# Adding the experts' results to x by accumulating transfers instead of VectorE additions

## The chip, the cores and the metric

The kernel runs on one core of a Trainium2 chip. The metric is the device time of one execution in microseconds. Before the change it is 1534.05 us, the median of three executions (1532.72 to 1534.25). A profile was taken of one further execution of the same kernel, and its own time was 1531.6 us.

## The reference, cut to what matters

x holds 4 sequences of 1024 tokens of 128 features, all float32. Six layers each add their result to x. The order is: token mixing, attention, token mixing, mixture of experts, a linear recurrence, mixture of experts. What the change touches is the routed half of the mixture of experts, which occurs twice with the same weights:

```python
logits = xf @ gate_w.T                       # xf: layernormed x, 4096 tokens x 128
probs = softmax(logits)
topw, topi = top_k(probs, 2)                 # two of eight experts for each token
topw = topw / (topw.sum(-1) + 1e-20)
routed = sum over experts e of  _ffn(xf, e) * comb[:, e]   # comb holds topw at topi, else 0
x = x + 0.5 * (shared + routed)
```

So each token has two results, one for each of its choices, which are scaled by their weights and are both added to x.

## The kernel before, in words

x lives in SBUF all the time as `k.x`, 128 partitions by 32 tiles by 128 features: tile n, partition p holds token 128 n + p. A sequence is 8 tiles (`TB`), a chunk is 4 (`TC`). The kernel is a row of stages, each a `Block` with one program per engine, and all engines meet at the end of each stage. Within a stage each engine works in the order in which its program is written, and semaphores tie the engines together.

An expert stage (`routed_stage`) first runs the shared expert and the routing. GpSimd scatters each normalized token twice to DRAM (`slots`), once for each choice, sorted by expert, with an extra column that holds the row of `results` where the result is to go (`m["rows"]`, filled from the constant `target`, line 1306). Then a loop of 72 steps (`SLOT_TILES`), each over a tile of 128 rows of one expert, loads the rows (SP, line 1187), transposes them, computes gate, up, silu, product and down, and scales the result on VectorE into one of 12 buffers `y` (line 1366). GpSimd scatters the 128 results of 512 bytes to `results` in DRAM (`store`, line 1588), and at the end waits until all stores have landed (line 1593).

`target` (lines 1066 and 1075) numbers the rows of `results` as 2 * token + choice, so the two results of a token are neighbours. When all stores have landed, SP issues four fetches of 1 MB (`Pairs.fetch`, line 1612), one for each sequence, to the SBUF space `pairs`, which is the same space as the rows that the routing had scattered. SP's program of the stage ends with their issue, and the transfers go on while the next stage opens. After the first expert stage there is also a short stage in between that clears semaphores (`recycle_stage`).

The first expert stage is followed by the recurrence (`recurrence_stage`). VectorE there does for each sequence `join(b)`: wait for the fetch, add the first results, wait for that addition's semaphore, add the second ones (lines 1616 and 1618), take the sums for the norm with `bn_stats` (8 instructions, line 1701) and the variance (`Factors.variance`, lines 98 to 103). `finish(b)` (lines 114 and 115) follows when ScalarE has taken the root (line 108). The order on VectorE is join 0, join 1, finish 0, finish 1, then join 2, and join 3 behind the first scan (line 1722). ScalarE works on norms (line 213), copies (line 1772) and drives (line 1776) of chunks, and its roots of sequences 2 and 3 stand in that order, so that they wait for the variance. GpSimd has no program in this stage.

The second expert stage is followed by `output_stage`: VectorE adds the two results for each chunk of 4 tiles (lines 1616 and 1618), and SP stores the chunk, 256 KB, to the output (line 1633), 8 in all.

Of the kernel before, what the change touches and what calls it, by code (L numbers as in the profile page):

```python
# [14 lines left out]
ALU = mybir.AluOpType  # L15
# [4 lines left out]
P = 128  # L20
D = 128
B, T = 4, 1024
NT = B * T // P
TB = T // P
CH = 512
TC = CH // P
CHUNKS = NT // TC
# [3 lines left out]
class Core:  # L31


    def __init__(self, nc, ctx):
        self.nc, self.ctx = nc, ctx
        self.stage, self.used = "", []
# [168 lines left out]
def chunk_tiles(n):  # L205
    return slice(n * TC, (n + 1) * TC)
# [414 lines left out]
class Attended:  # L621
# [46 lines left out]
    def add(self, k, dve, n, out):  # L668
        tokens = k.x[:, chunk_tiles(n), :]
        return dve.tensor_tensor(tokens, out.rearrange("p (j d) -> p j d", d=D), tokens, ALU.add)  # L670
# [376 lines left out]
CHOICES = 2  # L1047


SLOT_TILES = CHOICES * NT + E  # L1050
SLOTS = SLOT_TILES * P
ROW = D + 2
# [8 lines left out]
def moe_constants():  # L1061

    def wide(v):
        return np.broadcast_to(np.asarray(v, np.float32), (P, *np.shape(v)))

    token = np.arange(NT)[None, :] * P + np.arange(P)[:, None]
    return {
        "rank": wide(np.broadcast_to(E - np.arange(E), (NT, E))),
        "before": np.triu(np.ones((P, P), np.float32), 1),
        "ones": np.ones((P, P), np.float32),  # L1070
        "runs": wide(np.broadcast_to(np.arange(GT + 1) > 0, (E, GT + 1))),
        "regions": wide(REGION * np.arange(E)[:, None]),
        "tile_starts": wide(np.broadcast_to(P * np.arange(NT), (E, NT))),
        "slot_tile": wide(np.broadcast_to(np.arange(SLOT_TILES)[:, None], (SLOT_TILES, E))),
        "target": np.stack([token * CHOICES + c for c in range(CHOICES)], 1).astype(np.float32),
    }


# [37 lines left out]
def routed_stage(k, w, m, slots, results, split, scattered):  # L1116
# [5 lines left out]
    DEPTH = 12  # L1122
    r = {n: k.sem(n) for n in ("xn_ready turned xt_ready logits_ready copied shifted_ready exp_ready chosen counted "
                               "counts_read dve_link slots_ready table_ready upper_ready parted").split()}
    s = k.sems("gate_ready silu_done hidden_done down_done added")
    x = k.sems("ex_turned ex_upper_ready ex_xt_ready ex_gate_ready ex_silu_done ex_hidden_done ex_hidden_turned "
               "ex_ht_ready ex_down_done ex_scaled")
    loaded, stored = ([k.sem(f"{n}{j}") for j in range(DEPTH)] for n in ("loaded", "stored"))
    pool_passed = k.sem("pool_passed")
    Q = len(HID)  # L1130
    with ExitStack() as ctx:
# [4 lines left out]
        found, tiles, tiles_to = (k.sb(n, [P, E, 1], ctx=ctx) for n in ("found", "tiles", "tiles_to"))  # L1136
# [4 lines left out]
        rows = [k.sb(f"rows{j}", [P, ROW], ctx=ctx) for j in range(DEPTH)]  # L1141
# [12 lines left out]
        block = ctx.enter_context(nc.Block())  # L1154
# [19 lines left out]
        @block.sync  # L1174
        def _(sp):
            start(sp, [*s.values(), *x.values(), *loaded])
            sp.wait_ge(r["table_ready"], 1)
            sp.wait_ge(scattered, 16 * CHOICES * NT)

            def load(n, j):  # L1180
                if within(n):
                    row = nc.values_load(
                        m["address"][0:1, ds(n, 1)], engines=[mybir.EngineType.SP], min_val=0, max_val=E * REGION,
                        skip_runtime_bounds_check_because="routed_stage takes the minimum with E * REGION")

                    after(sp, x["ex_scaled"], n - DEPTH + 1)
                    sp.dma_start(rows[j][:, :], slots[ds(row, P), :]).then_inc(loaded[j], 16)

            steps(sp, load, 0)
            for q in range(DEPTH):  # L1190
                sp.wait_ge(stored[q], 16 * (SLOT_TILES // DEPTH))
            k.pairs.fetch(sp, results)

        @block.vector
        def _(dve):
# [374 lines left out]
        @block.gpsimd  # L1570
        def _(pool):

            pool.wait_ge(k.filled, FILLED)
            for g in range(GROUPS):
                for c in range(CHOICES):
                    pool.wait_ge(r["slots_ready"], g * CHOICES + c + 1)
                    if c:
                        pool.wait_ge(r["copied"], g + 1)
                    for n in range(g * GT, (g + 1) * GT):
                        pool.indirect_dma_start(slots[:, :], bass.IndirectOffsetOnAxis(m["slot"][c][:, n:n + 1], 0),  # L1580
                                                m["rows"][c][:, n, :], None).then_inc(scattered, 16)

            def store(n, j):
                if within(n):
                    pool.wait_ge(x["ex_scaled"], nth(n + 1))

                    pool.sem_inc(pool_passed, 1)
                    pool.indirect_dma_start(results[:, :], bass.IndirectOffsetOnAxis(index[j][:, :], 0), y[j][:, :], None,  # L1588
                                            bounds_check=B * T * CHOICES - 1, oob_is_err=False).then_inc(stored[j], 16)

            steps(pool, store, 0)
            for q in range(DEPTH):
                pool.wait_ge(stored[q], 16 * (SLOT_TILES // DEPTH))


class Pairs:

    def __init__(self, k):  # L1600
        self.space = k.sb("pairs", [P, CHOICES * NT * ROW])
        self.rows = [self.space[:, c * NT * ROW:(c + 1) * NT * ROW].rearrange("p (n f) -> p n f", f=ROW) for c in range(CHOICES)]
        self.both = self.space[:, 0:NT * CHOICES * D].rearrange("p (n f) -> p n f", f=CHOICES * D)

    def begin(self, k, name):
        self.fetched = [k.nc.alloc_semaphore(name=f"{name}_fetched{b}") for b in range(B)]

    def fetch(self, sp, results):
        pairs = results.rearrange("(n p c) d -> p n (c d)", p=P, c=CHOICES)
        for b in range(B):  # L1610
            tiles = slice(b * TB, (b + 1) * TB)
            sp.dma_start(self.both[:, tiles, :], pairs[:, tiles, :]).then_inc(self.fetched[b], 16)

    def add(self, k, dve, tiles, half_added):

        dve.tensor_tensor(k.x[:, tiles, :], k.x[:, tiles, :], self.both[:, tiles, 0:D], ALU.add).then_inc(*half_added[0:2])
        dve.wait_ge(half_added[0], half_added[2])
        return dve.tensor_tensor(k.x[:, tiles, :], k.x[:, tiles, :], self.both[:, tiles, D:2 * D], ALU.add)


def output_stage(k, results, out):

    nc = k.nc
    paired, added, stored = k.sem("paired"), k.sem("added"), k.sem("stored")
    with ExitStack() as ctx:
        block = ctx.enter_context(nc.Block())

        @block.sync
        def _(sp):
            out_tiles = out.rearrange("b (t p) d -> p (b t) d", p=P)  # L1630
            for n in range(CHUNKS):
                sp.wait_ge(added, n + 1)
                sp.dma_start(out_tiles[:, chunk_tiles(n), :], k.x[:, chunk_tiles(n), :]).then_inc(stored, 16)
            sp.wait_ge(stored, 16 * CHUNKS)

        @block.vector
        def _(dve):
            for n in range(CHUNKS):
                dve.wait_ge(k.pairs.fetched[n // 2], 16)
                k.pairs.add(k, dve, chunk_tiles(n), (paired, 1, n + 1)).then_inc(added, 1)  # L1640


def mixture(k, stage, name, w, slots, results, split):


    scattered = k.sem(name + "_scattered")
    if split:
        k.pairs = Pairs(k)
    k.pairs.begin(k, name)
    with ExitStack() as ctx:  # L1650
        m = {"rows": k.pairs.rows,
             "xt": k.sb(name + "_xt", [P, B * T], ctx=ctx),
             "slot": [k.sb(f"{name}_slot{c}", [P, NT], U32, ctx) for c in range(CHOICES)],
             "address": k.sb(name + "_address", [P, SLOT_TILES], U32, ctx),
             "expert": k.sb(name + "_expert", [P, SLOT_TILES], U32, ctx)}
        stage(name, routed_stage, w, m, k.regions.rows[0 if split else 1], results, split, scattered)
    if split:
        stage(name + "_recycle", recycle_stage)


def recurrence_stage(k, w, results):
# [1 line left out]

    nc = k.nc
    s = {n: k.sem(n) for n in ("xn_ready turned xt_ready input_ready driven scanned out_ready added exp_ready "
                               "consts paired joined normable").split()}
    own, factors = Factors(k, "_own"), Factors(k)
    XT = 3
    with ExitStack() as ctx:
# [9 lines left out]
        block = ctx.enter_context(nc.Block())  # L1679

        def sequence(b):
            return slice(b * TB, (b + 1) * TB)

        @block.vector
        def _(dve):

# [7 lines left out]

            def join(b):

                dve.wait_ge(k.pairs.fetched[b], 16)
                k.pairs.add(k, dve, sequence(b), (s["paired"], 1, b + 1)).then_inc(s["joined"], 1)
                dve.wait_ge(s["joined"], b + 1)
                for j in range(b * TB, (b + 1) * TB):  # L1700
                    last = dve.bn_stats(k.stats[:, j, :], k.x[:, j, :])
                own.variance(dve, last, sequence(b), b)
# [173 lines left out]
```

## Time and profile before

| | |
|---|---|
| median of three executions | 1534.05 us |
| the profiled execution, its own time | 1531.6 us |
| its span, first to last instruction | 1529.8 us |
| TensorE busy | 1327.0 us, 87% |
| VectorE busy | 1092.8 us, 71% |
| ScalarE busy | 893.8 us, 58% |
| GpSimd busy | 316.3 us, 21% |
| mean granted TensorE clock | 0.932 of full speed |
| DMA over the span | 128.54 MB, mean 84 GB/s |

The shares are those of the whole span; a stage can be far from them. In the rows further down, times are microseconds from the start of the span unless marked otherwise, and L1616 is line 1616 of the kernel. PE is TensorE, DVE is VectorE, ACT is ScalarE, POOL is GpSimd, and SPq is SP's queue, which issues transfers. The names of tiles in the profile begin with the stage in which a tile was allocated: `mix_pairs` is the space `pairs`.

### The profile page before, as it was taken

The page shows a single profiled execution, that of the slowest core. Times are in us where ns is not written, and L with a number is a line of the kernel's source. Part 1 is how long each engine was busy: PE and PEld are TensorE (multiplying, and loading weights), DVE is VectorE, ACT ScalarE, POOL GpSimd, SP SyncE. Part 2 cuts the span into 40 slices and gives each one's busy share as a digit, 9 for nine tenths or more (in the row PEclk, how much of TensorE's full clock was granted, in tenths as well). Part 3 has the DMA queues.
Part 4 walks back from the last instruction along what each step waited for, and adds up shares of the span by engine and source line. Part 5 has one row for each costly group of instructions (what it writes and reads, how often), then busy time and mean ns, then how long its engine had stood idle before and what let it go on. Part 6 is the DMA issues. An engine that isn't in the chain of part 4 may idle for free. (4 is left out here: it accounts for less than half of the span.)

```text
span 1529.8 us, 30099 instructions
## 1 busy us (share of the span) xinstructions
PE 1327.0 (87%) x8000; PEld 776.4 (51%) x8001; DVE 1092.8 (71%) x2023; ACT 893.8 (58%) x2013; POOL 316.3 (21%) x335
## 2 busy tenths in 40 slices
PE   3687999999999999999998468969996569879993
PEld 2432333333333333333333255559996356579993
DVE  4869899999999899999972376745553766535554
ACT  5420788888888888888876454425453533334551
POOL 1250000000000000000000115744443007734442
PEclk9895999999999999999999688989998679989997
DMA  6954232323332333222210001122222101122225
GB/s 217 345 154 142 82 85 76 94 89 94 102 94 94 100 103 103 71 87 91 84 52 4 16 1 35 53 59 63 59 61 86 48 2 51 52 63 60 60 55 174
DMA packets 77638, 128.54 MB, mean 84 GB/s; under 512 B 17002, under 2 KB 54512, under 8 KB 75912
## 3 DMA queue, kind: packets, MB, share of 16 engines
q1 hardware_dynamic: 68864, 110.76, 24.3%
q0 software_dynamic: 8704, 16.93, 3.4%
q8 instruction: 34, 0.56, 0.2%
q14 instruction: 36, 0.29, 0.1%
HBM read 65.75 MB, written 62.40 MB: 84 GB/s over the span
## 5 line engine op out<-in xcount | busy, mean ns | idle before, releaser
L922 DVE TENSOR_REDUCE attend_maxima<-attend_s 128x1 f32<-128x1024 f32 x512 | 601.8, 1220 | 62.7 <-PE attend_s L816 59.8
L987 ACT ACTIVATE attend_weights<-attend_st 128x512 f32<-128x512 f32 x1024 | 531.9, 599 | 129.8 <-PE attend_st L841 126.8
L841 PE MATMUL attend_st<-mix_q,mix_k 64*128 64x512 f32 x1024 | 370.5, 448 | 3.2 <-ACT attend_weights L987 2.0
L841 PEld LDWEIGHTS attend_st<-mix_q,mix_k 64*128 64x128 f32 x1024 | 169.1, 185 | 325.9 <-ACT attend_weights L987 295.1
L816 PE MATMUL attend_s<-mix_k,mix_q 64*128 64x512 f32 x1024 | 311.6, 465 | 16.4 <-DVE attend_maxima L922 10.7
L853 PE MATMUL attend_pv<-attend_weights,attend_v 128*32 128x512 f32 x2048 | 273.6, 606 | 1.7
L1588 POOL DMA_INDIRECT results<-moe_y,moe_index x144 | 141.3, 982 | 186.9 <-DVE moe_y L1366 180.7
L1349 DVE TENSOR_TENSOR moe_hidden<-moe_silu,moe_up 128x352 f32<-128x352 f32 x144 | 75.1, 521 | 125.0 <-ACT moe_silu L1554 123.3
L1554 ACT ACTIVATE moe_silu<-moe_gate 128x352 f32<-128x352 f32 x144 | 66.9, 464 | 148.5 <-PE moe_up L1459 148.5
L816 PEld LDWEIGHTS attend_s<-mix_k,mix_q 64*128 64x128 f32 x1024 | 126.8, 191 | 48.2 <-DVE attend_maxima L922 31.9
L797 POOL COPY attend_v<-mix_values 128x256 f32 (+1 forms) x16 | 6.4, 400 | 606.7 <-PE attend_pv L853 605.4
L1482 PE MATMUL moe_down<-w_down,moe_ht 128*128 (+1 forms) x864 | 120.9, 276 | 0.1
L1482 PEld LDWEIGHTS moe_down<-w_down,moe_ht 128*128 128x128 f32 (+1 forms) x864 | 107.7, 191 | 1.2 <-issue 0.5
L1580 POOL DMA_INDIRECT regions<-mix_pairs,recur_moe_slot x64 | 61.7, 965 | 106.0 <-DVE recur_moe_slot L1276 87.7
L853 PEld LDWEIGHTS attend_pv<-attend_weights,attend_v 128*32 128x32 f32 x2048 | 40.8, 108 | 65.7 <-issue 35.1
L1580 POOL DMA_INDIRECT regions<-mix_pairs,mix_moe_slot x64 | 62.7, 979 | 55.5 <-DVE mix_moe_slot L1276 37.2
L1470 PE MATMUL moe_ht<-ident,moe_hidden 128*128 128x128 f32 (+1 forms) x432 | 71.2, 273 | 3.3 <-issue 2.5
L1356 DVE TENSOR_TENSOR moe_xt_lower<-moe_turn,moe_xt_upper 128x128 fp32r<-128x128 f32 x144 | 42.0, 292 | 39.6 <-ACT moe_xt_upper L1566 33.3
L1515 ACT ACTIVATE moe_sh_silu<-moe_gate 128x512 f32<-128x512 f32 (+1 forms) x48 | 28.6, 596 | 59.0 <-PE moe_up L1401 58.9
L1206 DVE TENSOR_TENSOR moe_sh_hidden<-moe_sh_silu,moe_up 128x512 f32<-128x512 f32 (+1 forms) x48 | 32.9, 685 | 37.9 <-ACT moe_sh_silu L1515 37.5
L1455 PE MATMUL moe_gate<-mix_upper_gate,moe_xt_upper 128*128 x144 | 59.8, 415 | 0.1
L1560 ACT ACTIVATE moe_ht<-moe_ht 128x256 f32<-128x256 f32 x144 | 54.5, 379 | 5.4 <-PE moe_ht L1470 5.3
(207 smaller groups left out, 1817.3 us busy)
## 6 DMA issues: line engine op xcount, KB each, us to landing
regions<-filler SPq DMA_DIRECT2D x58, 585.0 KB, 4.8
mix_q<-query_halves SPq DMA_DIRECT2D x64, 256.0 KB
moe_rows<-regions SPq DMA_DIRECT2D x144, 65.0 KB, 1.8
mix_q<-query_halves SPq DMA_DIRECT2D x128, 64.0 KB
mix_pairs<-results SPq DMA_DIRECT2D x8, 1024.0 KB, 8.5
query_halves<-mix_q_parts SPq DMA_DIRECT2D x16, 256.0 KB, 4.2
mix_k<-key_halves SPq DMA_DIRECT2D x64, 64.0 KB
attended_sums<-attend_o_sb SPq DMA_DIRECT2D x128, 18.0 KB
```

Of the source, the lines that this page charges most:

```text
L816: last = pe.matmul(into[:, side * CH:(side + 1) * CH], q1[n % 2][rows, half, head(r), t * P:(t + 1) * P], k1[n % 2][rows, :], start=True, ...
L841: pe.matmul(st_ps[m % BANKS][:, :], k2[n % 2][rows, kt * P:(kt + 1) * P], q2[n % 2][rows, half, g, :], start=True, stop=True).then_inc(s[" ...
L853: last = pe.matmul(pv_ps[head(r) * 32:(head(r) + 1) * 32, :], v2[n % 2][:, kt, :], weights[kt % 2][:, r, :], start=(kt == 0), stop=(kt == ...
L922: dve.reduce_max(maxima[:, half, r % 2, r // 2, t:t + 1], s1_ps[m % 2][:, :], AX.X)\
L987: act.activation(weights[kt % 2][:, r, :], st_ps[(kt * 4 + r) % BANKS][:, :], ACT.Exp, scale=SCALE)\
L1349: dve.tensor_tensor(hidden[j % 2][:, :], silu[j % 2][:, :], up_ps[j % 2][:, 0:F], ALU.mult)\
L1455: pe.matmul(out[j % 2][:, 0:F], xt_upper[j][:, :], upper, start=True, stop=False)
L1470: last = pe.transpose(ex_ht_ps[0:width, h, :], hidden[(j - 1) % 2][:, first:first + width], k.ident[:, :])
L1482: last = pe.matmul(down_ps[j % 2][:, 0:D], ht[j % 2][0:width, h, :], w["down"][0:width, ds(e, 1), h, :].rearrange("p a f -> p (a f)"), sta ...
L1554: act.activation(silu[j % 2][:, :], gate_ps[j % 2][:, 0:F], ACT.Silu).then_inc(x["ex_silu_done"], 1)
L1580: pool.indirect_dma_start(slots[:, :], bass.IndirectOffsetOnAxis(m["slot"][c][:, n:n + 1], 0), m["rows"][c][:, n, :], None).then_inc(scatt ...
L1588: pool.indirect_dma_start(results[:, :], bass.IndirectOffsetOnAxis(index[j][:, :], 0), y[j][:, :], None, bounds_check=B * T * CHOICES - 1, ...
```

## The change

The constant numbers the rows of `results` by partition: choice c of the token in tile n and partition p goes to row c * 4096 + 32 p + n. Thus each choice has its own half of `results`, and within it each partition's 32 results stand one behind another, as in `k.x`; one sequence's are 4 KB in a row for each partition.

The space `pairs` and the class `Pairs` go. In their place `Joins.join(k, pool, c)` issues four transfers on GpSimd, one for each sequence, 512 KB each, which add choice c's results in DRAM to `k.x` in SBUF (`accum_op=ALU.add`). Choice 0 is issued at the end of `routed_stage`, behind the wait for all stores. Choice 1 is issued at the start of the following stage, each transfer behind a wait for choice 0's transfer of the same sequence. In the recurrence, `join(b)` on VectorE only waits for choice 1's transfer and takes the sums. In `output_stage` VectorE has no program, and SP stores whole sequences of 512 KB, four in all, each behind a wait for choice 1's transfer. The rows that the routing scatters get buffers of their own that last for the stage.

```diff
-    token = np.arange(NT)[None, :] * P + np.arange(P)[:, None]
+    result_row = np.arange(P)[:, None] * NT + np.arange(NT)[None, :]
...
-        "target": np.stack([token * CHOICES + c for c in range(CHOICES)], 1).astype(np.float32),
+        "target": np.stack([result_row + c * B * T for c in range(CHOICES)], 1).astype(np.float32),
...
             steps(sp, load, 0)
-            for q in range(DEPTH):
-                sp.wait_ge(stored[q], 16 * (SLOT_TILES // DEPTH))
-            k.pairs.fetch(sp, results)
...
             steps(pool, store, 0)
             for q in range(DEPTH):
                 pool.wait_ge(stored[q], 16 * (SLOT_TILES // DEPTH))
+            k.joins.join(k, pool, 0)
...
+class Joins:
+    def __init__(self, k, name, results):
+        self.results = results.rearrange("(c p n) d -> c p (n d)", c=CHOICES, p=P)
+        self.joined = [[k.nc.alloc_semaphore(name=f"{name}_joined{c}{b}") for b in range(B)] for c in range(CHOICES)]
+
+    def join(self, k, pool, c):
+        for b in range(B):
+            if c:
+                pool.wait_ge(self.joined[c - 1][b], 16)
+            pool.dma_start(k.x[:, b * TB:(b + 1) * TB, :].rearrange("p n d -> p (n d)"),
+                           self.results[c, :, b * TB * D:(b + 1) * TB * D], accum_op=ALU.add).then_inc(self.joined[c][b], 16)
...
 def output_stage(k, results, out):
+        @block.gpsimd
+        def _(pool):
+            k.joins.join(k, pool, 1)
...
-            for n in range(CHUNKS):
-                sp.wait_ge(added, n + 1)
-                sp.dma_start(out_tiles[:, chunk_tiles(n), :], k.x[:, chunk_tiles(n), :]).then_inc(stored, 16)
-            sp.wait_ge(stored, 16 * CHUNKS)
-
-        @block.vector
-        def _(dve):
-            for n in range(CHUNKS):
-                dve.wait_ge(k.pairs.fetched[n // 2], 16)
-                k.pairs.add(k, dve, chunk_tiles(n), (paired, 1, n + 1)).then_inc(added, 1)
+            for b in range(B):
+                tiles = slice(b * TB, (b + 1) * TB)
+                sp.wait_ge(k.joins.joined[1][b], 16)
+                sp.dma_start(out_tiles[:, tiles, :], k.x[:, tiles, :]).then_inc(stored, 16)
+            sp.wait_ge(stored, 16 * B)
...
-        m = {"rows": k.pairs.rows,
+        m = {"rows": [k.sb(f"{name}_rows{c}", [P, NT, ROW], ctx=ctx) for c in range(CHOICES)],
...
 def recurrence_stage(k, w, results):
+        @block.gpsimd
+        def _(pool):
+            k.joins.join(k, pool, 1)
...
             def join(b):
 
-                dve.wait_ge(k.pairs.fetched[b], 16)
-                k.pairs.add(k, dve, sequence(b), (s["paired"], 1, b + 1)).then_inc(s["joined"], 1)
-                dve.wait_ge(s["joined"], b + 1)
+                dve.wait_ge(k.joins.joined[1][b], 16)
                 for j in range(b * TB, (b + 1) * TB):
                     last = dve.bn_stats(k.stats[:, j, :], k.x[:, j, :])
```

## Rows read from the trace of the kernel before

**Rows 1.** The page's part 1: busy time, share and instructions by engine.
```profile
span 1529.8 us, 30099 instructions
PE 1327.0 (87%) x8000; PEld 776.4 (51%) x8001; DVE 1092.8 (71%) x2023; ACT 893.8 (58%) x2013; POOL 316.3 (21%) x335
```

**Rows 2.** The chain of waits, 1498 to 1530: start, length, what.
```profile
1506.44 2.12 DMA results<-moe_y,moe_index
...
1511.37 12.08 DMA mix_pairs<-results
1523.47 0.70 DVE x L1616
...
1525.53 0.69 DVE x L1618
```

**Rows 3.** Tile pairs: durations ns min/median/max, first and last start, forms.
```profile
L1616 DVE TENSOR_TENSOR x<-x,mix_pairs x12: 684/692/1226, 1186.1 to 1524.8; 128x512 f32<-128x512 f32 x8, 128x1024 f32<-128x1024 f32 x4
L1618 DVE TENSOR_TENSOR x<-x,mix_pairs x12: 691/692/1226, 1187.4 to 1525.5; 128x512 f32<-128x512 f32 x8, 128x1024 f32<-128x1024 f32 x4
```

**Rows 4.** Timeline: one of 144 stores, and SP's four last fetches.
```profile
1498.08 0.98 POOL L1588 DMA_INDIRECT results<-moe_y,moe_index  x1 [1.09 <-DVE moe_y L1366]
...
1508.65 5.83 SPq L1612 DMA_DIRECT2D mix_pairs<-results  x4
```

**Rows 5.** Stretches of the end: engines' busy us, granted clock, DMA share, GB/s.
```profile
1511.00:1514.00 3.00, 0.00 (x0) 0.00 (x0) 0.00 (x0) 0.00 (x0) 0.00 (x0) 0.50 1.02 353
...
1517.00:1520.00 3.00, 0.00 (x0) 0.00 (x0) 2.90 (x6) 0.00 (x0) 0.00 (x0) 0.50 1.10 349
...
1523.00:1526.00 3.00, 0.00 (x0) 0.00 (x0) 2.72 (x5) 0.00 (x0) 0.00 (x0) 0.50 1.15 346
```

**Rows 6.** The DMA page of 1508.6 to 1530, in slices of 0.535 us.
```profile
GB/s 0 0 40 86 289 392 381 373 274 339 366 364 360 346 348 348 350 345 352 350 343 352 346 348 348 342 336 348 346 346 344 347 345 345 348 345 347 179 4 0
DMA packets 8384, 6.29 MB, mean 294 GB/s; under 512 B 192, under 2 KB 8384, under 8 KB 8384
```

**Rows 7.** Timeline of the recurrence's start: start, length, instruction, idle before and releaser.
```profile
1176.87 6.16 SPq L1612 DMA_DIRECT2D mix_pairs<-results  x4
1183.96 1.28 ACT L1758 ACT_TABLE_LOAD   x1 [11.92 <-PEq L136]
...
1186.09 1.23 DVE L1616 TENSOR_TENSOR x<-x,mix_pairs 128x1024 f32<-128x1024 f32 x1
...
1193.53 1.64 DVE L1701 BATCH_NORM_STATS2 stats<-x 128x6 f32<-128x128 f32 x8
...
1196.43 3.19 ACT L213 ACTIVATE recur_xn<-x,shift,rstd 128x128 f32<-128x128 f32 x8
...
1197.03 1.23 DVE L1616 TENSOR_TENSOR x<-x,mix_pairs 128x1024 f32<-128x1024 f32 x1
...
1202.08 0.30 ACT L108 ACTIVATE root<-var,eps 128x8 f32<-128x8 f32 x1 [1.98 <-DVE var L103]
...
1205.09 1.22 DVE L1722 TENSOR_TENSOR_SCAN recur_state<-recur_decay,recur_drive 128x512 f32<-128x512 f32 x1 [3.05 <-ACT recur_drive L1776]
...
1209.28 1.65 DVE L1701 BATCH_NORM_STATS2 stats<-x 128x6 f32<-128x128 f32 x8
...
1211.80 0.30 ACT L108 ACTIVATE root<-var,eps 128x8 f32<-128x8 f32 x1 [6.74 <-DVE var L103]
```

**Rows 8.** Timeline of GpSimd's scatters of the second routing, one of 64.
```profile
1262.24 0.96 POOL L1580 DMA_INDIRECT regions<-mix_pairs,recur_moe_slot  x1 [0.30 <-issue]
```

**Rows 9.** The fills' issues, then three stretches with a full DMA.
```profile
regions<-filler SPq DMA_DIRECT2D x58, 585.0 KB, 4.8
...
45.00:50.00 5.00, 4.17 (x27) 3.13 (x26) 4.86 (x12) 3.06 (x7) 1.04 (x1) 1.00 1.02 404
55.00:60.00 5.00, 0.69 (x7) 0.50 (x5) 4.79 (x16) 1.09 (x1) 0.00 (x0) 0.81 1.03 409
...
70.00:80.00 10.00, 8.32 (x33) 3.84 (x32) 9.74 (x11) 1.95 (x8) 7.61 (x5) 1.00 0.91 190
```

More of the change, by code:

```diff
@@ L1593, in _ @@
                 pool.wait_ge(stored[q], 16 * (SLOT_TILES // DEPTH))
[L1596 to L1609, printed above, removed]
-        for b in range(B):
[L1611 to L1618, printed above, removed]
+            k.joins.join(k, pool, 0)
[4 more added lines that the diff above has]
+    def join(self, k, pool, c):
+        for b in range(B):
+            if c:
+                pool.wait_ge(self.joined[c - 1][b], 16)
+            pool.dma_start(k.x[:, b * TB:(b + 1) * TB, :].rearrange("p n d -> p (n d)"),
+                           self.results[c, :, b * TB * D:(b + 1) * TB * D], accum_op=ALU.add).then_inc(self.joined[c][b], 16)
 def output_stage(k, results, out):
     nc = k.nc
-    paired, added, stored = k.sem("paired"), k.sem("added"), k.sem("stored")
+    stored = k.sem("stored")
     with ExitStack() as ctx:
         block = ctx.enter_context(nc.Block())
+        @block.gpsimd
+        def _(pool):
+            k.joins.join(k, pool, 1)
         @block.sync
@@ L1630, in _ @@
             out_tiles = out.rearrange("b (t p) d -> p (b t) d", p=P)
-            for n in range(CHUNKS):
-                sp.wait_ge(added, n + 1)
-                sp.dma_start(out_tiles[:, chunk_tiles(n), :], k.x[:, chunk_tiles(n), :]).then_inc(stored, 16)
-            sp.wait_ge(stored, 16 * CHUNKS)
-        @block.vector
-        def _(dve):
-            for n in range(CHUNKS):
-                dve.wait_ge(k.pairs.fetched[n // 2], 16)
-                k.pairs.add(k, dve, chunk_tiles(n), (paired, 1, n + 1)).then_inc(added, 1)
+            for b in range(B):
[3 more added lines that the diff above has]
+            sp.wait_ge(stored, 16 * B)
 def mixture(k, stage, name, w, slots, results, split):
     scattered = k.sem(name + "_scattered")
-    if split:
-        k.pairs = Pairs(k)
-    k.pairs.begin(k, name)
+    k.joins = Joins(k, name, results)
     with ExitStack() as ctx:
-        m = {"rows": k.pairs.rows,
+        m = {"rows": [k.sb(f"{name}_rows{c}", [P, NT, ROW], ctx=ctx) for c in range(CHOICES)],
              "xt": k.sb(name + "_xt", [P, B * T], ctx=ctx),
@@ L1665, in recurrence_stage @@
     s = {n: k.sem(n) for n in ("xn_ready turned xt_ready input_ready driven scanned out_ready added exp_ready "
-                               "consts paired joined normable").split()}
+                               "consts normable").split()}
     own, factors = Factors(k, "_own"), Factors(k)
```

## The prediction
> **What bounds the kernel now.** I began with the page's shares [rows 1]: TensorE is busy 87% of a 1529.8 us span and VectorE 71%. The sum over the run says little here, because the edited code stands in two short stretches where TensorE is nearly empty: the step from the first expert stage into the recurrence, and the last 21 us, from SP's first fetch at 1508.65 on. So I went to the chain of waits of the end [rows 2]. There the reader sees the last scatter of results land (issued at 1506.44, 2.12 us), then the fetch of the results (12.08 us on the fourth one), and behind it two pairs of additions of 0.7 us each; the span ends 3.6 us after the last of them. The group of additions [rows 3] shows 24 of them: 8 of 1.23 us over 128x1024 at the recurrence's start, 16 of 0.69 us at the end.
>
> Next came SP's issues, the stretches of the end and the DMA's own page of the same stretch [rows 4 to 6]. From 1511 to 1526 the DMA share is 1.02 to 1.15 at 345 to 356 GB/s: all 16 engines are full. The traffic is 6.29 MB, 4.19 of fetched results and 2.10 of output. VectorE is as busy as 2.9 of 3 us, but the additions run beside a full DMA, and only the last 2.7 us stand behind it. The end is bound by transfers.
>
> The recurrence's start is bound otherwise [rows 7]. The fetches are issued at 1176.87 and their issue takes SP 6.16 us; the stage opens at 1183.96. The first sequence's rows are there before VectorE gets to them (the additions start at 1186.09 with no wait), and VectorE works without a gap up to 1196.7. ScalarE waits for it three times: the first norm starts at 1196.43, then 1.98 us and 6.74 us of waiting for the variances of sequences 2 and 3. VectorE bounds this stretch, and 2.5 us of additions stand in each `join`.
>
> **Parts with no price.** The numbers put into `target` change where a result goes, not how many are stored: 144 scatters of one instruction each. Consecutive partitions of one tile of tokens go from 1 KB apart to 16 KB apart, which may make each scatter land later; ScalarE, VectorE and TensorE set the 2.07 us step of the loop (0.98 + 1.09 [rows 4]), 12 buffers deep, so the cover is some 20 us, and only the last scatter's landing (2.12 us [rows 2]) is on the path. If it took half as long again, each end of an expert stage would lose 1 us. The buffers for the rows move from a permanent space to the stage's own, without an instruction. VectorE loses 24 additions. SP loses eight issues at the ends of the expert stages and GpSimd gains sixteen: four at each end of an expert stage behind its existing wait for all stores, and four in each following stage behind one wait per sequence. Nothing else is queued on GpSimd in the recurrence until the scatters of the second expert stage, some 75 us later.
>
> **Price of an issue on GpSimd.** Direct transfers by GpSimd are nowhere in the trace. Its scatters come every 1.26 us when nothing holds them (0.96 plus 0.30) [rows 8]. I take 1.26; four are 5.0 us against SP's 6.16 [rows 7] and 5.83 [rows 4], so the barrier after them comes 1 us sooner, at most. Were it 2 us, four would be 8 and the stage would open 2 us later, but that decides only if the transfers are faster than that.
>
> **Price of an accumulating transfer.** This is the term that decides, and the trace has no such transfer. One moves 512 KB out of `results` onto x. Bounds from rows: written as a plain copy with long packets it goes at 404 to 409 GB/s (the fills, 585 KB over 128 partitions, 4.7 KB a packet [rows 9]), that is 1.30 us. But x has to be read too before it can be written, so each engine reads 8 KB for each 4 KB that it writes; with the engines already at a share of 1.02 in plain copies nothing is left beside which to hide that, and 1.05 MB at 404 GB/s are 2.60 us. At the 350 GB/s of today's 1 KB packets [rows 5] it would be 3.0 us. The far end is the slowest full stretch, 190 GB/s at a share of 0.91 [rows 9]: 5.5 us. I take 2.60 us, a count of reads at the rate of the row with the nearest packet size. Eight are 20.8 us of full DMA, against 12 us for today's four fetches.
>
> The Trainium skill bears on this in a sentence of its own: "Collectives: The Full Stack", section "The bandwidth ceiling: the fold count and why AG ≠ RS ≠ AR", says that the adding in the DMA engine is not what costs, that a reduce needs two reads through one read ring, and that it so reaches half of a copy's rate. No row here shows it; by that rule one transfer would be twice 1.30 us, while by a rule of bytes delivered it would be 1.30, and the end would not lengthen.
>
> **The end, added up.** The last scatter has landed at 1508.6, as now. GpSimd's first transfer moves data 1.3 us after its issue (SP's fetch of 1508.65 shows its first bytes in the slice that starts at 1509.7 [rows 6]; I add 0.2). GpSimd issues the fourth by 1513.7, the stage opens at about 1514.3, sequence 0 of the first choice has landed by then (1508.7 + 1.3 + 2.6 + 0.9 = 1513.5), so the second choice's transfers queue behind the first's without a gap. The output of 2.10 MB takes 6.0 us at 347 GB/s, 1.5 for each sequence; three of its four transfers mix with the accumulating ones. So the last accumulation lands at 1508.7 + 1.3 + 20.8 + 4.5 + 0.9 = 1536.2, where 0.9 is the time from the last bytes to the end (the last slices of [rows 6]). The last output then takes 3.6 us as now (the last addition starts at 1525.53 and ends at 1526.2 [rows 2]) plus 0.75 for being 512 KB and not 256: 4.4. End at 1540.6 against 1529.8: **+10.8 us**. VectorE's 2.7 us behind the DMA are gone, and are in this sum.
>
> **The recurrence, added up.** Data move from 1176.9 + 1.3. The sixth transfer (second choice, sequence 1) lands at 1178.2 + 15.6 + 0.9 = 1194.7, the seventh at 1197.3, the eighth at 1199.9. Before, sequence 1's sums started at 1193.53 and the norm at 1196.43, 2.9 later; now the norm starts at 1197.6, **1.2 later**. ScalarE, when it did not wait, would have come to the root of sequence 2 at 1202.08 - 1.98 = 1200.1; now 1201.3. VectorE, without additions, has that variance 2.5 us after it starts the sums (as sequence 3's now, 1209.28 to 1211.80 [rows 7]), and it starts them at 1197.03 + 1.2 = 1198.2: 1200.7, in time. So here we are **0.8 ahead**. The scan moves from 1205.09 to 1204.3, and sequence 3's sums, which stood behind two additions at 1209.28, start at 1205.96: **3.3 ahead**, and all of it passes to ScalarE, whose 6.74 us of waiting ended on this variance. What is late next is ScalarE and TensorE in turn, at their present pace. TensorE has the same work there and begins it about 1 us later; I cost its clock at nothing, within 1 us.
>
> Sum: +10.8 - 3.3 = **+7.5 us**. The profiled execution took 1531.6 us, 1.8 more than its span, so this is 1539.1 by its own time; the median of the runs shown is 1534.05, 2.45 above the profiled one, and the change on it gives **1541.5 us**.
>
> **Rivals.** First, one mechanism that ends on the other side: the read of x runs beside the read of results, at no cost, so a transfer is 1.30 us. For it: share and GB/s rise and fall together in the copies, so one count of bytes is all that I can see, and SBUF may answer on a path that HBM does not use. Against: the same engines must do both. At the end the DMA would have 10.4 + 6.0 us of work and finish at 1510 + 16.4, with about 2 us of gaps and landing: 1528.5, or -1.3. At the recurrence, the stage opens at 1182.8, after four issues of 1.26 us and the barriers, transfer six is issued 1.3 us later and lands at 1187.6, the norm would start at 1190.5 (5.9 sooner), the root of sequence 2 would go 7.9 sooner and that of sequence 3 10.4 sooner. Together -11.7: **1522.4 us**. It decides from the point where a transfer costs under 2.0 us: at 1.95 the end is +5.6 and the recurrence about -7, so near no change.
>
> Second, a slower adder: each engine takes its second read only when the first is in, or adds more slowly than it copies. For it: a wait for a reply in each 4 KB has no row against it. Against: nothing shows it either, and copies keep their queue full. At 4.0 us a transfer the end is +22 (the added 1.4 eight times) and the recurrence turns to +5, as its norm starts 9.6 later and two additions are regained: +27, **1561 us**. At 5.5 us it would be +34 and +16, **1584 us**.
>
> Third, the forecast's mechanism at the lower rate of 3.0 us: +14.0 at the end, and the norm of the recurrence starts 3.6 later, of which sequence 2 regains 2.0 and sequence 3 another 2.5: -0.9. **1547 us**. It belongs to the forecast's own case.
>
> **How the numbers follow.** Forecast's case, 2.4 to 3.3 us a transfer: 0.53, own range 1538 to 1550. Hidden read, under 2.0: 0.18. Between the two, 2.0 to 2.4: 0.05. Slower adder: 0.24, two thirds of it below 1566. The range 1527 to 1566 leaves out some 0.2: the fast end of the first rival and the tail of the second. A measurement of this kernel can tell 0.2%, 3 us, from no change. Faster by more: most of the first rival, 0.17. Within: 0.05. Slower: 0.78.
>
> **What would show it.** In the stretches of the end, the DMA should be full from 1510 to 1536 with no additions on VectorE, and each accumulating transfer after the first should land 2.6 us behind the one before. In the recurrence the batch sums of sequence 1 should start at about 1194.7, ScalarE's waits for the variances should be gone for sequence 2 and near 4 us for sequence 3, and the second expert stage should start 3 us sooner than before. The forecast is wrong if transfers land 1.3 us apart, if the stores of the expert loop show ScalarE or VectorE waiting for a buffer, or if the four issues of GpSimd take more than 6 us.

## The result and the profile after

The kernel after takes 1554.31 us (median of four executions, 1553.22 to 1555.67), the one before 1533.67, measured beside it: ratio 1.0137, 95% interval 1.0125 to 1.0149. The profiled execution took 1553.92 us with a span of 1552.1. Forecast were 1541.5 us with a range that ended at 1566. The direction was right; the change cost 20.6 us and not 7.5, and one step of the sum is why.

The busy times moved as the edit says, and show nothing of it. From the page of the kernel after, against [rows 1]:

```profile
span 1552.1 us, 30065 instructions
PE 1325.5 (85%) x8000; PEld 775.4 (50%) x8001; DVE 1072.5 (69%) x1999; ACT 893.4 (58%) x2013; POOL 330.6 (21%) x351
```

VectorE lost 24 instructions and 20 us, GpSimd gained 16. The time is in the gaps. The timeline of the kernel after around the start of the recurrence (start, length, instruction, idle before it and its releaser), against [rows 7]:

```profile
1175.02 0.98 POOL L1585 DMA_INDIRECT results<-moe_y,moe_index  x1 [0.30 <-issue]
1177.77 3.60 POOL L1607 DMA_DIRECT2D x<-results  x4 [1.76 <-DMA results<-moe_y,moe_index]
1195.01 1.28 ACT L1747 ACT_TABLE_LOAD   x1 [22.61 <-PEq L136]
...
1195.41 3.52 POOL L1607 DMA_DIRECT2D x<-results  x4 [14.04 <-SPq L1656]
...
1201.02 1.65 DVE L1690 BATCH_NORM_STATS2 stats<-x 128x6 f32<-128x128 f32 x8 [3.92 <-DMA x<-results]
...
1206.57 3.19 ACT L213 ACTIVATE recur_xn<-x,shift,rstd 128x128 f32<-128x128 f32 x8
...
1210.14 0.29 ACT L108 ACTIVATE root<-var,eps 128x8 f32<-128x8 f32 x1
...
1217.46 0.30 ACT L108 ACTIVATE root<-var,eps 128x8 f32<-128x8 f32 x1 [4.23 <-DVE var L103]
```

The first choice's four transfers are issued at 1177.77 and take GpSimd 3.6 us. Then no engine starts anything until 1195.0. The stage opened 9.3 us after the issue of the last store in the kernel before (1174.66 to 1183.96); now it is 20.0. Here is what the DMA did meanwhile, in stretches of the kernel after (busy us of the five engines, granted clock, DMA share, GB/s), against [rows 5]:

```profile
1179.00:1190.00 11.00, 0.00 (x0) 0.00 (x0) 0.00 (x0) 0.00 (x0) 2.37 (x3) 0.50 1.01 185
1190.00:1195.00 5.00, 0.00 (x0) 0.00 (x0) 0.00 (x0) 0.00 (x0) 0.00 (x0) 0.50 0.06 11
...
1516.50:1527.00 10.50, 0.00 (x0) 0.00 (x0) 0.00 (x0) 0.00 (x0) 2.41 (x3) 0.50 1.00 185
1527.00:1533.00 6.00, 0.00 (x0) 0.00 (x0) 0.00 (x0) 0.00 (x0) 0.51 (x1) 0.50 0.13 26
...
1543.00:1552.10 9.10, 0.00 (x0) 0.00 (x0) 0.00 (x0) 0.00 (x0) 0.00 (x0) 0.50 0.99 271
```

Full for 11 us at 185 GB/s, then idle, twice. The transfers of the first choice were over before the next stage opened. At the end the same (timeline, against [rows 4]):

```profile
1512.62 0.98 POOL L1585 DMA_INDIRECT results<-moe_y,moe_index  x1 [0.30 <-issue]
1515.32 3.60 POOL L1607 DMA_DIRECT2D x<-results  x4 [1.71 <-DMA results<-moe_y,moe_index]
1532.49 3.47 POOL L1607 DMA_DIRECT2D x<-results  x4 [13.57 <-PEq L1615]
```

From the issue of the first choice to that of the second it is 17.6 us in one place and 17.2 in the other. SP's fetches before, which were in flight too when their stage ended, never held one back.

### The profile page after: what moved, and what is told of

Same layout as the page of the kernel before. It is cut to its first block and busy times, and to the rows that moved or that the text cites. A ratio compares the mean times of both kernels' runs of the same rounds, so it can differ in the third digit from the quotient of the medians.

```text
span 1552.1 us, 30065 instructions
## 1 busy us (share of the span) xinstructions
PE 1325.5 (85%) x8000; PEld 775.4 (50%) x8001; DVE 1072.5 (69%) x1999; ACT 893.4 (58%) x2013; POOL 330.6 (21%) x351
## 5 line engine op out<-in xcount | busy, mean ns | idle before, releaser
L1551 ACT ACTIVATE moe_silu<-moe_gate 128x352 f32<-128x352 f32 x144 | 66.7, 463 | 148.8 <-PE moe_up L1456 148.8
L1577 POOL DMA_INDIRECT regions<-recur_moe_rows,recur_moe_slot x64 | 61.8, 965 | 88.4 <-DVE recur_moe_slot L1273 70.1
L1577 POOL DMA_INDIRECT regions<-mix_moe_rows,mix_moe_slot x64 | 62.8, 981 | 55.1 <-DVE mix_moe_slot L1273 36.8
```

What stands on the lines that cost most here:

```text
L1551: act.activation(silu[j % 2][:, :], gate_ps[j % 2][:, 0:F], ACT.Silu).then_inc(x["ex_silu_done"], 1)
```

## The experiments

For a common measure I took two lengths from the timelines of the profiled executions: A, from the issue of the last store of the first expert stage to the first norm of the second one, and B, from the last store of the second to the end of the span. Before: A = 1241.33 - 1174.66 = 66.7 and B = 1529.8 - 1506.44 = 23.4 us. Medians of unlike runs differ by a microsecond or so through the rest of the kernel; A and B leave that out. Each ratio is against executions of the kernel before that ran beside the run in question (medians 1532.9 to 1533.7), so it can differ a little from the quotient of two medians of this table.

| kernel | A | B | median, us | ratio to before, 95% |
|---|---|---|---|---|
| before | 66.7 | 23.4 | 1533.4 | |
| after | 70.7 | 39.5 | 1554.3 | 1.0137 (1.0125 to 1.0149) |
| e1, after without drain | 63.9 | 32.5 | 1541.0 | 1.0050 (1.0034 to 1.0065) |
| e2, both choices issued later | 70.6 | 38.7 | 1554.5 | 1.0142 (1.0127 to 1.0158) |
| e3, before with the new numbering | 66.6 | 22.4 | 1532.7 | 0.9996 (0.9987 to 1.0005) |
| e4, before, fetched by GpSimd | 79.7 | 34.8 | 1557.5 | 1.0159 (1.0144 to 1.0175) |
| e5, before without drain | 66.6 | 23.3 | 1532.6 | 0.9999 (0.9989 to 1.0008) |
| e6, e1 with a wait for landing | 68.4 | 36.6 | 1548.1 | 1.0106 (1.0090 to 1.0121) |
| e7, e1 with plain transfers | 56.9 | 24.0 | 1524.3 | 0.9947 (0.9929 to 0.9965) |
| e8, e3 without drain | 63.7 | 22.8 | 1530.0 | 0.9983 (0.9974 to 0.9992) |
| e9, e8 with half the recurrence's joins accumulating | 60.5 | 22.5 | 1527.4 | 0.9965 (0.9951 to 0.9979) |
| e10, e3 with the same half, all drains kept | 63.5 | 22.3 | 1528.2 | 0.9967 (0.9955 to 0.9979) |

The theory: at the end of a block GpSimd carries out a drain (the option `no_gpsimd_drain` leaves it out), and that waits until its own outstanding transfers have landed. The rival: accumulating transfers are slow or stop others, wherever they stand.

**e1, the kernel after without the drain.**

```diff
-        block = ctx.enter_context(nc.Block())
+        block = ctx.enter_context(nc.Block(no_gpsimd_drain=True))   # expert stage, and the stage that clears semaphores
...
+            sp.wait_ge(k.joins.left, 1)          # end of SP's program
...
+            pool.sem_inc(k.joins.left, 1)        # GpSimd, all stores landed
             k.joins.join(k, pool, 0)
```

Not shown: the semaphores of GpSimd's stores and scatters are no longer cleared and used again. e5 below has the same edit on the kernel before.

> The kernel after, but the blocks of the expert stage and of the semaphore-clearing stage end without GpSimd's drain; SP waits instead for a semaphore that GpSimd raises when all stores have landed, before it issues the first choice's transfers. The semaphores of GpSimd's transfers are not recycled. Theory A (the block's end waits on GpSimd until its own outstanding transfers have landed, about 12 us at each of the two places): the next stage opens at about 1183 again, the second choice's transfers queue behind the first's, and the time is the forecast's 1541 us (1538 to 1545). Rival B (accumulating transfers are what costs, wherever they are issued): unchanged, 1552 to 1555 us.

1541.0 us, as theory A had it. GpSimd's timeline at the end of e1:

```profile
1509.88 3.60 POOL L1611 DMA_DIRECT2D x<-results  x4 [1.84 <-DMA results<-moe_y,moe_index]
1515.91 0.84 POOL L1611 DMA_DIRECT2D x<-results  x1 [2.43 <-DMA x<-results]
1518.39 0.85 POOL L1611 DMA_DIRECT2D x<-results  x1 [1.64 <-DMA x<-results]
1520.89 0.84 POOL L1611 DMA_DIRECT2D x<-results  x1 [1.65 <-DMA x<-results]
1523.38 0.85 POOL L1611 DMA_DIRECT2D x<-results  x1 [1.65 <-DMA x<-results]
```

The second choice is now issued 6.0 us after the first, each transfer as soon as its first choice has landed, and these follow one another at 2.5 us. That is the picture that the forecast had drawn. The DMA stays full, at 202 GB/s in this stretch of e1 (columns as above):

```profile
1183.00:1193.00 10.00, 0.00 (x0) 0.00 (x0) 0.09 (x1) 0.00 (x0) 2.81 (x4) 0.50 1.06 202
```

But more went with the drain than the wait for landing. At the recurrence of e1, VectorE begins before GpSimd's four issues are over:

```profile
1178.93 3.60 POOL L1611 DMA_DIRECT2D x<-results  x4 [1.88 <-DMA results<-moe_y,moe_index]
...
1181.04 0.38 DVE L1682 TENSOR_SCALAR recur_skip<-ident,w_skip 128x128 f32<-128x128 f32 x1 [6.13 <-PEq L136]
```

The issues end at 1182.5, so the stage's end of e1 does not wait for them either. e1 alone can't say which of these waits cost the time; e4 and e6 take them apart.

**e4, the kernel before with its fetch moved to GpSimd.** No transfer accumulates here.

```diff
-            for q in range(DEPTH):
-                sp.wait_ge(stored[q], 16 * (SLOT_TILES // DEPTH))
-            k.pairs.fetch(sp, results)
...
+            k.pairs.fetch(pool, results)         # GpSimd, behind its wait for all stores
```

> The kernel before with one edit: GpSimd issues the four plain fetches of 1 MB, behind its wait for all stores, and SP does not. Theory A: the stage ends only when 4.19 MB have landed, 14 us after the issue and not 6 to 7, so the additions start 8 us later at each place, and at the end the output no longer overlaps the fetch: 1550 us (1546 to 1555). Rival B (only accumulating transfers are slow or hold the stage): 1533 to 1537 us.

1557.5 us, worse than the change itself, and beyond what I gave theory A. The rival is out: plain transfers do the same once GpSimd issues them. The first instruction of VectorE in the recurrence, in the timeline of e4:

```profile
1177.79 3.63 POOL L1610 DMA_DIRECT2D mix_pairs<-results  x4 [1.75 <-DMA results<-moe_y,moe_index]
...
1196.85 0.28 DVE L1685 TENSOR_SCALAR recur_skip<-ident,w_skip 128x128 f32<-128x128 f32 x1 [22.96 <-PEq L136]
```

The opening is 19.1 us behind the issue of 4.19 MB, and the additions come wholly behind it; that is why A grew by 13.0 where the change's grew by 4.0. When the DMA falls silent is in this stretch of e4:

```profile
1190.00:1196.00 6.00, 0.00 (x0) 0.00 (x0) 0.00 (x0) 0.00 (x0) 0.00 (x0) 0.50 0.35 118
```

118 GB/s over 6 us are 0.71 MB, 2.0 us at the 350 GB/s of full stretches with 1 KB packets [rows 5], so I estimate that the last bytes moved at 1192.0, and the stage opened 4.8 us behind them. In the kernel after, 11 GB/s from 1190 to 1195 are 0.3 us at 185 GB/s, so the last bytes moved at 1190.3, and the stage opened 4.7 us behind them. The time from the issue differs by 1.8 us, the time from the last byte by none that can be seen: the stage's end follows the landing.

**e2, both choices issued in the following stage.** Nothing is outstanding at the end of the expert stage.

```diff
-            k.joins.join(k, pool, 0)             # end of the expert stage
...
+            k.joins.join(k, pool, 0)             # start of the recurrence and of the output stage
             k.joins.join(k, pool, 1)
```

> The kernel after, but both choices' transfers are issued at the start of the following stage, none at the end of the expert stage, so GpSimd has nothing outstanding when that stage ends. All drains stay. Theory A: no wait at the end of the expert stage; the first transfer is issued about 3 us later than in the kernel after in the recurrence and 1 us later at the end, but the idle gap between the choices is gone: 1543 us (1540 to 1547). Rival B: 1554 to 1558, as the issue is later and nothing else changes. Rival C (the end of a block costs a fixed 4 to 5 us on GpSimd once it has issued direct transfers, outstanding or not): 1548 to 1552.

1554.5 us, no gain, which neither A nor C had said. It lies in rival B's range, but e1 and e4 speak against B, and the timeline has another reason. Timeline of e2:

```profile
1175.82 0.98 POOL L1585 DMA_INDIRECT results<-moe_y,moe_index  x1 [0.30 <-issue]
1185.45 3.60 POOL L1606 DMA_DIRECT2D x<-results  x4 [8.64 <-SPq L1656]
1191.30 0.84 POOL L1606 DMA_DIRECT2D x<-results  x1 [2.25 <-DMA x<-results]
```

The stage does open early, at 1185.0, and the second choice follows the first without a gap. But the first is issued 9.6 us behind the last store, where it was 2.75. I had written 3 us later at the recurrence and 1 at the end; it is 6.9 and 6.3. So a stage end takes some 9 us behind the last store even with nothing of GpSimd's left in flight but stores that have landed. In e1 VectorE began 5.0 us behind the last store (1176.07 to 1181.04), in e2 9.2. In neither is a direct transfer of GpSimd waited for, so these 4.2 us are the drains' own. e2 traded a gap of 7 us in the middle for a later start of as much.

**e5, control: the kernel before without the drain.** The same two blocks, nothing else.

> Control for the first experiment: the kernel before, with the same blocks ending without GpSimd's drain. If the drain, with nothing outstanding, takes some 4 us more than a plain end but runs beside SP's issue of the fetches (6.16 and 5.83 us), the time is that of before, 1533 us within 2. If it stood behind SP's issue, each place would give 4 us back: 1525 us. The gain of the first experiment over the kernel after is the drain's only as far as this control does not share it.

1532.6 us, no change. Before, the drain is hidden under SP's 6 us of issuing. So what e1 gained over the kernel after isn't something that the kernel before would share, and the drain cost nothing that its trace could show. The two waits end nearly together there: SP's issue alone opens the recurrence 9.4 us behind the last store (e5), the drain alone 9.1 us (e3 and e10, whose SP has less to issue), and both together 9.3.

**e6, the wait without the drain.**

```diff
             k.joins.join(k, pool, 0)
+            for b in range(B):
+                pool.wait_ge(k.joins.joined[0][b], 16)
+            pool.sem_inc(k.joins.left, 1)        # and SP waits for 2 instead of 1
```

> The first experiment (no drain) with the wait put back by hand: at the end of the expert stage GpSimd waits until the first choice's four transfers have landed, and SP's end of the stage waits for that. If the drain's cost is only the wait for landing, the time is that of the kernel after, 1554 us. If the drain adds a fixed 4 to 5 us behind the landing at each of the two places, it is 1544 to 1547 us, and the wait for landing alone costs the difference to 1541.

1548.1 us, a little over the second case. From the first choice's issue to the second's, in the timeline of e6:

```profile
1177.99 3.60 POOL L1614 DMA_DIRECT2D x<-results  x4 [1.88 <-DMA results<-moe_y,moe_index]
1192.94 3.52 POOL L1614 DMA_DIRECT2D x<-results  x4 [11.34 <-SPq L1663]
...
1512.51 3.60 POOL L1614 DMA_DIRECT2D x<-results  x4 [1.84 <-DMA results<-moe_y,moe_index]
1526.69 3.47 POOL L1614 DMA_DIRECT2D x<-results  x4 [10.58 <-PEq L1622]
```

15.0 and 14.2 us, against 17.6 and 17.2 with the drain and 5.9 and 6.0 in e1. By medians, the 13.3 us between e1 and the kernel after split into 7.1 for the wait until the issues are over and the transfers have landed (1548.1 - 1541.0) and 6.2 for the drain beyond it. By A and B together they split into 8.6 and 5.2. So the wait is somewhat over half, and the drain beyond it costs 2.3 to 3 us at each place.

**e7, the price of accumulating.** e1 without `accum_op`: x is overwritten, so the additions are left out.

> The first experiment with plain transfers in place of accumulating ones, the same bytes from the same queue: x is overwritten by the results instead of added to, so the addition is left out. By the forecast's price (reading x costs a second read, 2.6 against 1.3 us) one transfer takes 1.3 us, the DMA moves about 400 GB/s and the time is near the 1522 us of the first rival, 1520 to 1527. If the adding or GpSimd's queue as such were the slow part in some other way, the rate of this run would stay near 205 GB/s and the time near 1541.

1524.3 us; one stretch and GpSimd's issues of the second choice in e7:

```profile
1180.00:1187.00 7.00, 0.00 (x0) 0.00 (x0) 1.32 (x4) 1.49 (x2) 2.23 (x5) 0.50 1.01 387
```

```profile
1182.13 0.53 POOL L1611 DMA_DIRECT2D x<-results  x1 [2.01 <-DMA x<-results]
1183.43 0.53 POOL L1611 DMA_DIRECT2D x<-results  x1 [0.77 <-DMA x<-results]
```

1.30 us between these two issues and 1.38 on average over the four, at 387 GB/s, against 2.5 us at 202 GB/s in e1. The two prices of the forecast were 1.30 and 2.60. It also says what accumulating costs: 16.7 us between e7 and e1.

**e3 and e8, the numbering alone.** SP fetches eight plain transfers with 4 KB packets, VectorE adds; e8 leaves the drain out as well.

```diff
-        pairs = results.rearrange("(n p c) d -> p n (c d)", p=P, c=CHOICES)
+        halves = results.rearrange("(c p n) d -> c p n d", c=CHOICES, p=P)
...
-            sp.dma_start(self.both[:, tiles, :], pairs[:, tiles, :]).then_inc(self.fetched[b], 16)
+            for c in range(CHOICES):
+                sp.dma_start(self.both[:, c, tiles, :].rearrange("p n d -> p (n d)"), halves[c, :, tiles, :].rearrange("p n d -> p (n d)")).then_inc(self.fetched[b], 16)
```

> The kernel before with the change's numbering of results alone: SP fetches plain, eight transfers of 512 KB with 4 KB packets in place of four of 1 MB with 1 KB packets, and VectorE adds as before. Expected by the rates of long and short packets (404 against 350 GB/s): 1.7 us less at the end, and about 2 us less at the recurrence as SP issues fewer descriptors: 1530 us, 0.9975 of before. If the scatter to rows 16 KB apart costs something in the expert loop, it shows here as a time above before, 1536 or more.

> The change's numbering alone, with SP's plain fetches and VectorE's additions, and the same blocks ending without GpSimd's drain. The third experiment's shorter issue by SP (4.18 against 6.16 us at the recurrence) was covered by the drain, as its stage opened 9.1 us after the last store was issued, as before. Without the drain the stage opens about 2 us sooner at each place, and VectorE, which bounds the recurrence's start, passes it on: 1530 us (1528 to 1532), below the kernel before. If the transfers and not the opening are late there: 1532.7 as in the third experiment.

e3 is no different from before. SP's issue at the recurrence did shrink from 6.16 to 4.18 us, but A stayed at 66.6: the drain under it is as long. B fell by 1.0. With the drain gone as well (e8), A falls by 3.0 and the kernel beats before. At the end the earlier opening gains nothing: B is 22.8, against 22.4 in e3, as the transfers bound that stretch. The stores to rows 16 KB apart cost nothing that shows.

**e9 and e10, accumulating only where VectorE bounds.** In the recurrence sequences 2 and 3 are joined by accumulating transfers, 0 and 1 by fetch and addition; the end stays as in e3. e9 issues the first choice at the end of the expert stage, without drains; e10 keeps all drains and issues both choices in the recurrence.

```diff
-            k.pairs.fetch(sp, results)
+            k.pairs.fetch(sp, results, range(2) if split else range(B))
...
+        @block.gpsimd                             # recurrence; e9 has the first of these in the expert stage
+        def _(pool):
+            k.pairs.accumulate(k, pool, results, 0)   # sequences 2 and 3 alone
+            k.pairs.accumulate(k, pool, results, 1)
...
             def join(b):
-                dve.wait_ge(k.pairs.fetched[b], 16 * CHOICES)
+                if b < 2: ...                     # as before
+                else:
+                    dve.wait_ge(k.pairs.joined[1][b - 2], 16)
```

> The eighth experiment, and in the recurrence only sequences 2 and 3 are joined by accumulating transfers (four of 512 KB by GpSimd: first choice at the end of the expert stage, second at the start of the recurrence); sequences 0 and 1 and the whole end keep SP's plain fetch and VectorE's additions. If the step that failed is only the stage's end, this takes the recurrence's gain without its loss: SP issues half as much, so the stage opens about 2 us sooner, and two waits lose 2.0 and 2.5 us of additions, with 15.6 us of transfers over by 1195, before VectorE asks for sequence 2: 6 us under the eighth experiment, 1524 us. If the two queues share the engines so that sequences 0 and 1 come late, up to 4 us of it are lost: 1528 us.

> The same split, but with every drain kept and nothing outstanding on GpSimd at a stage's end: both choices of sequences 2 and 3 are issued at the start of the recurrence. The stage opens 9 us after the last store as before; the second choice of sequence 3 lands about 13 us after the opening, and VectorE asks for sequence 2 at 13 us. Expected: the two additions' 4.5 us off the third experiment, 1528 us; if the last transfers are late by 2 us, 1530.

Both beat the kernel before: 1527.4 and 1528.2 us. e9 came out at the worse of its two figures, for the reason that stood there: VectorE waits 3.19 us for sequence 1's plain fetch. GpSimd's first transfers were issued 0.5 us behind SP's there; in e10, where they are issued 7 us later, there is no such wait.

```profile
1190.81 1.23 DVE L1629 TENSOR_TENSOR x<-x,mix_pairs 128x1024 f32<-128x1024 f32 x1 [3.19 <-DMA mix_pairs<-results]
```

e10 opens as late as before, and lies within e9's interval; it needs no drain left out, so it is the one I would keep.

## Why the prediction was wrong, point by point

- **The step that failed** is the one on the stage's end. The forecast has the stage open at 1514.3 and at 1182.8, as soon as GpSimd has issued, "so the second choice's transfers queue behind the first's without a gap". It carried over to GpSimd what the trace shows of SP, whose fetches were in flight while the next stage opened [rows 7]. GpSimd's end of a block waits for its transfers: the recurrence opened 20.0 us behind the last store instead of 9.3. e4 shows it for plain ones, e1 and e6 take it apart, 7.1 us for the wait and 6.2 for the drain beyond it by medians. None of the rivals named it, though the forecast listed the queue that the change moves the transfers to. With that step put right by e1, the kernel takes 1541.0 us where the sum said 1541.5. That the two are so close is in part chance: over A and B, e1 is 6.4 us above before where the sum said 7.5, and its stage opens 5.0 us behind the last store where the forecast had some 8.
- **No row of before showed it.** The drain was there, and alone it would have opened the stage 9.1 us behind the last store (e3, e10). SP's issue alone did so at 9.4 (e5), and hid it. The 0.9 us from the end of SP's issue to the opening, which the forecast took for the price of a stage's end, is no trace of the drain: e5, without a drain, has 1.1.
- **The price of an accumulating transfer**, the term that was to decide, was right: 2.60 us forecast, 2.5 in e1, 1.3 to 1.4 without the adding. "Collectives: The Full Stack" of the Trainium skill, section "The bandwidth ceiling: the fold count and why AG ≠ RS ≠ AR", has a reduce at half of a copy's rate, and these traces agree: 202 against 387 GB/s. That two reads are the reason is not shown by any run here. The first rival (1522.4 us) is refuted for accumulating transfers. e7 is near its figure with 1524.3, with A at -9.8 where it had -10.4 and B at +0.6 where it had -1.3.
- **The issue on GpSimd** was put too high, at 1.26 us; it takes 0.84 to 0.9 for an accumulating transfer and 0.53 for a plain one of the same shape. It decided nothing, as forecast. Its first issue behind the last store was not counted in full: 2.7 us behind the store's issue, where SP's was 2.2. The numbering is not the reason, as e4 has 2.7 with the old one and e3 2.2 with the new one.
- **The recurrence**, forecast at -3.3: e1 gives -2.8 in A, the kernel after +4.0. ScalarE's wait for sequence 2 is gone and the one for sequence 3 is 4.23 us, as forecast near 4, in e1 as in the kernel after. The sums of sequence 1 start at 1203.67 and not at 1194.7 (in e1 at 1197.38, with its last store 1.4 us later than before).
- **The end**, forecast at +10.8: e1 gives +9.2 in B, the kernel after +16.1.
- **Parts with no price** held: no engine of the expert loop waits for a buffer, and e3 puts the numbering at nothing or a little less.
- **The slower adder**, with 0.24 of the chance, held the range's upper end up, so the time lies within it, for a reason other than its own.

## What to carry to other kernels

Before a transfer moves to another engine's queue, ask what that engine does at the next stage's end: in these kernels a transfer of GpSimd that was outstanding there was waited for by all engines, one of SP was not. An accumulating transfer saves VectorE's time only where VectorE bounds and the DMA is free; at an end that is bound by transfers it loses, as each takes nearly twice as long as a plain one (B: +9.2 us even without the drain), while in the recurrence half of the joins gave 3.2 us back with all drains in place (e10). And a gap that is covered by something longer has no row: to price a step that moves, look at what stands beneath the thing that is taken away.

## What the runs showed of the hardware that I had not expected

- A block's end with GpSimd's drain waited for landed data of plain and accumulating transfers alike. Beyond the landing it cost 2.7 and 3.0 us (17.6 and 17.2 us against 15.0 and 14.2 from one choice's issue to the next), and with nothing in flight 4.2 us more than an end without (e2 against e1, where two block ends follow one another). At the end of the kernel, where one block end stands, e10 opens 8.6 us behind the last store and not 9.1, against 5.0 for two ends without drains in e1. So an estimate is that at least 3.6 of the 4.2 us stand at the first of the two; no run tried it by itself.
- GpSimd's issue of an accumulating transfer of 128 rows of 4 KB took 0.84 to 0.9 us, of a plain one 0.53, and of a plain one of 1 MB in 1 KB pieces (e4) 0.91; the scatters of 128 rows took 0.98.
- Two queues at once went to the harm of the first: in e9 a plain fetch issued before GpSimd's transfers landed 3.2 us later than VectorE could use it, and in e10, with GpSimd's transfers 7 us later, none was late.
